# Feed forward: the two rounding activations at two positions in a row, the running maximum one position later

## What was changed

In ScalarE's loop the second rounding activation (with its waits) moves from the position of the first one to the next position, behind that position's tap and silu. In VectorE's loop the running maximum, with the folds at the end of a tile, moves from positions with p % 4 == 3 to the next one, p % 4 == 0, behind that position's two taps. No instruction is added or taken away.

```diff
         if p >= HC + LAG - 2 and (p - HC - LAG + 2) % 4 == 0 and G < NS // 4:
 
             s.wait_ge(S["hm"], G + 1)
-            h0, q0 = (4 * G % RING) * TCH, (4 * G % QRING) * TCH
+            h0 = (4 * G % RING) * TCH
             s.activation(HS[:, h0:h0 + 1024], HS[:, h0:h0 + 1024], AF.Identity,
                          bias=g["MAG"][:, 0:1]).then_inc(S["hround"], 1)
+        G = (p - HC - LAG + 1) // 4
+        if p >= HC + LAG - 1 and (p - HC - LAG + 1) % 4 == 0 and G < NS // 4:
+
+            h0, q0 = (4 * G % RING) * TCH, (4 * G % QRING) * TCH
             if G >= 4:
 
                 done = G - 3
...
-        if p % 4 == 3 and p > 3 and (p - 7) // 4 < NS // 4:
-            G = (p - 7) // 4
+        if p % 4 == 0 and p > 4 and (p - 8) // 4 < NS // 4:
+            G = (p - 8) // 4
             v.wait_ge(S["habs"], G + 1)
             if G % 8 == 0:
                 v.tensor_copy(AM[:], g["AB"][:]).then_inc(S["hamx"], 1)
```

## The program it belongs to

```python
def act_quant(x):
    scale = 127.0 / jnp.clip(jnp.max(jnp.abs(x), axis=-1, keepdims=True), 1e-05)
    return jnp.clip(jnp.round(x * scale), -128, 127) / scale
...
h = bit_linear(x, w1)                       # 1024 -> 4096, activations and weights quantized
h = depthwise_conv1d(h.transpose(0, 2, 1), conv_w, conv_b)   # three taps along the tokens
h = h.transpose(0, 2, 1)
h = jax.nn.silu(h)
return bit_linear(h, w2)                    # 4096 -> 1024, h quantized per token
```

## Where the time went without the edit

| | before |
|---|---|
| time, median of 3 runs | 2704.82 us (2701.02 to 2706.53) |
| the profiled execution | 2706.13 us, span 2704.6 us |
| TensorE matmul busy | 2238.1 us (83%) |
| ScalarE busy | 1867.0 us (69%) |
| VectorE busy | 1610.3 us (60%) |
| GpSimd busy | 628.2 us (23%) |
| mean granted TensorE clock, slowest core | 0.924 of full speed |

### One profiled run, no edit

The page is one execution under the profiler, slowest core; times in us unless marked ns, Lnnn a source line. Parts: engine busy times, 40 slices in busy tenths (PEclk is TensorE's granted clock), DMA queues, the critical chain, the costliest instruction groups (busy, mean ns, idle before and its releaser), DMA issues.

```text
span 2704.6 us, 54964 instructions; the slowest of 8 cores (2680.0 to 2704.6 us)
## 1 busy us (share of the span) xinstructions
PE 2238.1 (83%) x17540; PEld 1277.0 (47%) x17540; DVE 1610.3 (60%) x3387; ACT 1867.0 (69%) x2471; POOL 628.2 (23%) x552
## 2 busy tenths in 40 slices
PE   4888888892688888996789999999984678888898
PEld 1434344441455555562345555555541455555563
DVE  2367787623777787772325545445433778777772
ACT  2567788811677777884259999999940677777785
POOL 2222222100032333332232222221100033322432
PEclk9989989895899999998799999999997799999999
DMA  7576676266101111002511000100028101111000
GB/s 205 157 211 202 215 219 195 98 208 222 40 9 48 48 48 40 32 32 78 164 65 39 17 17 17 48 2 2 2 75 290 63 17 48 47 48 40 32 32 32
DMA packets 103866, 230.26 MB, mean 85 GB/s; under 512 B 8226, under 2 KB 57508, under 8 KB 102564
## 3 DMA queue, kind: packets, MB, share of 16 engines
q1 hardware_dynamic: 103588, 226.75, 25.9%
HBM read 184.78 MB, written 41.94 MB: 84 GB/s over the span
## 4 chain that ended last, share of the span: by engine, by line
PE 45%; DVEq 14%; DVE 12%; ACT 9%; issue 8%; DMA 7%; POOL 2%; SPq 1%; ACTq 1%; POOLq 0%
PE f_y L1120 8%; PE f_h L1104 7%; PE s L524 7%; ACT PR L676 5%; DVEq L1368 4%; PE o0b L546 4%; PE m0b L484 4%; PE s L472 3%; PE o1b L546 3%; DVEq L1358 3%; DVE T L1356 3%; PE m0a L484 2%; PE o2b L546 2%; ACT T L1203 2%; DVE U L1359 2%
## 5 line engine op out<-in xcount | busy, mean ns | idle before, releaser
L676 ACT ACTIVATE PR<-s,LC 128x1024 bf16<-128x1024 f32 (+1 forms) x832 | 840.1, 1067 | 154.3 <-PE s L524 116.5
L1104 PE MATMUL f_h<-XQT,W1T 128*128 128x258 bf16 x4096 | 577.7, 289 | 116.5 <-DVE U L1359 109.7
L1104 PEld LDWEIGHTS f_h<-XQT,W1T 128*128 128x128 fp8e4 x4096 | 413.7, 103 | 297.3 <-issue 159.7
L1120 PE MATMUL f_y<-W2T,HQ 128*128 128x512 fp8e4 x2048 | 531.8, 389 | 22.7 <-ACT HQ L1236 15.1
L1285 POOL TENSOR_TENSOR HS<-HS,SB 128x1024 f32<-128x1024 f32 x128 | 326.5, 2581 | 320.9 <-ACT SB L1248 320.7
L1203 ACT ACTIVATE T<-f_h,CONVB,CONVP 128x256 f32<-128x256 f32 x512 | 284.4, 555 | 120.1 <-PE f_h L1104 115.5
L524 PE MATMUL s<-QT,KT 64*128 64x512 bf16 (+3 forms) x1664 | 326.5, 387 | 47.2 <-ACT PR L676 43.8
L1356 DVE SCALAR_TENSOR_TENSOR T<-f_h,CONVP,T 128x256 f32<-128x256 f32 x512 | 245.8, 480 | 187.8 <-ACT T L1203 161.6
L1120 PEld LDWEIGHTS f_y<-W2T,HQ 128*128 128x128 bf16 x2048 | 199.5, 99 | 208.5 <-issue 55.1
L1359 DVE SCALAR_TENSOR_TENSOR U<-f_h,CONVP,T 128x256 f32<-128x256 f32 x512 | 247.8, 484 | 39.7 <-issue 1.7
L1212 ACT ACTIVATE HS<-U 128x256 f32<-128x256 f32 x512 | 207.9, 406 | 49.4 <-DVE U L1359 49.4
(11 more groups left out here) (160 smaller groups left out, 2695.9 us busy)
## 6 DMA issues: line engine op xcount, KB each, us to landing
WU<-w SPq DMA_DIRECT2D x64, 512.0 KB, 5.4
AXIN<-w SPq DMA_DIRECT2D x44, 512.0 KB, 4.9
AXIN<-x SPq DMA_DIRECT2D x32, 512.0 KB, 6.1
AXIN<-xb SPq DMA_DIRECT2D x32, 512.0 KB, 5.6
WST<-wqkv SPq DMA_DIRECT2D x24, 512.0 KB, 7.9
xa<-AXIN SPq DMA_DIRECT2D x16, 512.0 KB, 3.9
XIN<-xa SPq DMA_DIRECT2D x16, 512.0 KB, 5.0
W1T<-w1q SPq DMA_DIRECT2D x8, 1024.0 KB, 15.4
```

Source lines behind the costliest of these rows:

```text
L676: s.activation(free_ap(PR, (n % PRING) * 1024 + r * 128, w), free_ap(SC[n % 2], r * 128, w), AF.Exp, scale=0.125, bias=LC[:, 28 + c % 2:29 ...
L1104: mm = t.matmul(g["f_h%d" % (n % 3)][:, 0:XW], W1T[:, d * DH + ch * 128:d * DH + (ch + 1) * 128], XQT[:, x0 + d * XW:x0 + (d + 1) * XW], s ...
L1120: mm = t.matmul(g["f_y%d" % (2 * k + half)][:], HQ[:, (m % QRING) * TCH + k * 128:(m % QRING) * TCH + (k + 1) * 128], W2T[:, ch * D + half ...
```

## Timing with the edit

Run time went up by 2.1%.

The change makes the kernel 2.1% slower: the ratio of the time after to the time before is 1.0213, with a 95% interval from 1.0179 to 1.0247. The ratio stands for about 58 us of 2706 us. The rows of the changed kernel are from its core 6, which took 2738.4 us at a clock of 0.931 (core 6 of the kernel before: 2703.5 us at 0.927).

A forecast was written before the change was run, and what follows sets the result against it. The prediction took VectorE's late taps to bound the stage in about half of the groups of four positions, TensorE's own pace in the rest. 35 us gained less 16 lost gave about 19 us faster, 2686 us, range 2655 to 2725.

The forecast's parts named there:

- the strongest way to the other side: Rounded-tile wait of 0.5 us in nearly all 128 groups, ScalarE's taps held back: 64 added, 35 gained, 2734 us; slower: 0.34.
- The step that failed: On ScalarE, the absolute values at the next position wait longer for VectorE's maximum, mostly where VectorE is late; no size given.
- The term for the rounded tile: TensorE's second product waits some 0.4 us for ScalarE's later rounding in about 40 undisturbed groups of both stages: 16 us lost.
- The term for the taps: On VectorE, a tap pair slips ahead of the blocked maximum, 0.5 to 1 us per affected group: about 35 us gained.

## Afterwards

### Why the prediction was wrong

The prediction was 19 us faster, from 35 us gained at VectorE's taps less 16 us lost at the rounded tile; measured is a loss of 58 us. Its range ended at 2725 us. The outcome that it named as the strongest way to the other side, 2734 us, had the direction and half of the size. Of that outcome's two mechanisms one, ScalarE's taps held back by the wait for the maximum, was right but had no price of its own (its 64 us are 0.5 us for the rounded tile in each of 128 groups); the other, the wait for the rounded tile, came in 98 places and did not make the kernel slower.

- **The main cause: the absolute values wait for the maximum.** ScalarE writes each group's absolute values into one buffer (AB). Before the change it did so two positions after VectorE had read the last group's out of it; with the maximum one position later only one position is left. Between its tap and the absolute values ScalarE then does a silu (0.41 us), a rounding (1.15), a tap (0.56) and a silu (0.41), 2.5 us in sum; VectorE does two taps (0.48 each) and a maximum of 1.21 us, 2.2 us in sum, but up to 3.4 us for the maximum alone beside GpSimd's multiplications, and any lateness of VectorE is added. ScalarE's wait for the maximum went from 24 to 178 us, and VectorE's wait for the first taps behind it from 155 to 192 us. With a second buffer for the absolute values the wait was gone, and the ratio to the kernel before fell from 1.0213 to 1.0053, about 43 us, while the same second buffer in the kernel before gave 1.0001.
- **The step that failed** is the sentence that the absolute values "will also wait longer for the maximum, mostly where VectorE is late already". It stands in no term of the sum, so this wait was priced at nothing. The wait did come where VectorE was late, but a late VectorE now stops ScalarE too, whose taps VectorE needs next: with the maximum alone moved, ScalarE waited 212 us for it, VectorE waited 241 us for ScalarE's taps (155 before), and the ratio was 1.0328.
- **A second cost was not in the prediction at all.** One maximum of each tile now runs directly ahead of VectorE's eviction of the second product, and TensorE waits for the eviction 33 us instead of 7. With two buffers, putting this one maximum back took the ratio from 1.0053 to 0.9940, about 31 us. In the kernel with one buffer this share was not measured by itself. With both costs away the kernel is 16 us faster than before; 43 and 31 less 16 are the 58 us lost.
- **The term for the rounded tile: right mechanism, number and price wrong.** Forecast were 0.4 us in 40 groups, 16 us. Measured were 69.1 us in 98 waits, 0.7 us each and 54 us more than before. One reason for the longer wait can be read where the 0.4 us were worked out: the tap was taken to start when the fill ended, at 2350.67 us, but ScalarE's first rounding activation ran until 2350.92. Yet the wait did not make the kernel slower: with only the second rounding activation moved and the maximum left in its place, TensorE waited 54.5 us for the tile and the ratio was 0.9962. On core 1 of that kernel against core 0 of the kernel before, TensorE's wait for the taps fell from 109.7 to 88.8 us, and the first and second products were busy 15 and 10 us less (577.7 to 562.3 and 531.8 to 521.4). That these make up the price is argued from the rows, not shown by a run.
- **The term for the taps: the wait fell, but not shown by the forecast mechanism.** The 35 us were to come from taps that slip into time in which the maximum stood blocked, in 28 groups with statistics and some of 28 with token rounding (the loop has 26 of each over both feed forwards). TensorE's wait for VectorE's last tap fell from 108 to 91 us, 17 us, on core 6. But it fell as far, to 88.8 us, with the maximum left in its place and only the rounding moved, and it rose to 119.3 us with the maximum alone moved. Nor did VectorE get the blocked time back. In the changed kernel all maxima took 4 us less, and the first instruction of the token rounding 9 us more, core 6 before and after:

```profile
L1367 DVE TENSOR_TENSOR AM<-AM,AB 128x1024 f32<-128x1024 f32 x112 | 191.5, 1710 | 4.3 <-ACT AB L1220 4.3
...
L1325 DVE TENSOR_SCALAR XN<-XN,FSC 128x1024 f32<-128x1024 f32 x32 | 25.6, 799 | 5.9 <-issue 5.3
```

```profile
L1371 DVE TENSOR_TENSOR AM<-AM,AB 128x1024 f32<-128x1024 f32 x112 | 187.1, 1671 | 3.9 <-ACT AB L1220 3.9
...
L1329 DVE TENSOR_SCALAR XN<-XN,FSC 128x1024 f32<-128x1024 f32 x32 | 34.9, 1090 | 2.9 <-issue 2.3
```

What the maximum's move gives when both costs are away is not shown: the ratio is 0.9940 (0.9926 to 0.9953) with the move, two buffers and the one maximum put back, and 0.9962 (0.9934 to 0.9990) with the rounding moved alone, so the intervals overlap. The profiled executions hint at some 10 us: the two feed forwards took 1193 us together as the mean of the eight cores (1190 to 1200) against 1203 (1201 to 1206). That the 16 us gained there are near the 19 us forecast is luck, since neither term of the sum came out.

### What to carry to other kernels

Before an operation is moved later on its engine, list everybody who waits for what it releases, the writer of its input buffer first: with one buffer, a reader one position later is a writer one position later, and a second buffer shows at once whether that is the price. Then look at what the operation now stands directly in front of, since one unlucky place in eight here cost about 31 us, over one per cent. And a wait that grows on the busiest engine is not yet a loss: here 39 us more of it went along with a faster kernel, so the halves of a two-engine change are best timed one by one.

### What the runs showed of the hardware

VectorE's running maximum, with both inputs in SBUF, took 1.21 to 1.23 us when GpSimd stood still and up to 3.37 us (core 6 of the changed kernel) when GpSimd's multiplications of about 2.6 us each ran beside it, while the taps, which read one input from PSUM, kept their 0.48 us. The Trainium skill, page "SBUF — State Buffer", section "Who interferes with whom", says that a VectorE instruction with two SBUF inputs contends with a GpSimd instruction that reads SBUF; the trace agrees. The first instruction of the token rounding has one SBUF input and was held up too: on core 6 it took 0.74 to 0.75 us where no multiplication was running at its start, and 1.82 to 1.88 us in the 10 of 32 cases of the changed kernel where one was (1 of 32 in the kernel before, 2.24 us). What had not been expected is that starting the maximum one position later hardly changes its own mean, 1710 ns before and 1671 ns after, and moves part of the meeting with GpSimd to the token rounding.

A wait of TensorE can cost more than its length. In the kernel before, core 0, the first product at 2366.99 us came after a wait of 2.15 us and its eight matmuls took 1.81 us instead of 1.06. Below stand this row and the stretches before, around and behind it (length of the stretch, then busy us and counts of TensorE's matmuls and weight loads, VectorE, ScalarE and GpSimd, then granted clock, DMA share, GB/s):

```profile
2366.99 1.81 PE L1104 MATMUL f_h<-XQT,W1T 128*128 128x258 bf16 x8 [2.15 <-DVE U L1359]
```

```profile
2357.00:2366.00 9.00, 7.23 (x48) 4.55 (x48) 8.17 (x14) 7.19 (x13) 6.06 (x3) 1.00 0.01 2
2366.00:2372.00 6.00, 5.01 (x24) 2.96 (x25) 4.62 (x9) 3.42 (x6) 0.00 (x0) 0.72 0.00 1
2372.00:2380.00 8.00, 8.00 (x62) 5.49 (x61) 4.04 (x9) 6.65 (x14) 0.00 (x0) 1.00 0.01 2
```

The granted clock was 0.72 of full speed in the middle stretch, between the levels of 1.2 and 2.4 GHz, and full before and behind it. Not every such wait does this: the wait of 2.52 us ahead of the first product at 2357.61 us on the same core was longer, and its eight matmuls took 1.05 us. The kernel with only the second rounding activation moved had a mean clock of 0.937 on the median core of both dies where the kernel before had 0.929 and 0.927.
